# The negated maxima of a softmax as extra rows of a product: keys copied a second time

**Profiler page.** One profiled execution on the slowest core, in us unless ns is written; L12 is line 12 of the kernel. 1 busy time (PEld: TensorE's weight loads), 2 busy tenths in 40 slices (PEclk: granted clock), 3 DMA queues, 4 the chain that ended last, 5 costly groups with the idle time before them and its releaser, 6 DMA issues.

```text
span 2166.9 us, 37407 instructions
## 1 busy us (share of the span) xinstructions
PE 1915.0 (88%) x12774; PEld 1418.8 (65%) x12886; DVE 1340.1 (62%) x2518; ACT 782.2 (36%) x1411; POOL 776.1 (36%) x544
## 2 busy tenths in 40 slices
PE   5999999999999999999999999866797699995872
PEld 3677777777777777777777777643534467773762
DVE  5676776776776776776667766658614655557104
ACT  3444444444444454454454454302210132221120
POOL 3435535445444544544454454216001000000461
PEclk9999999999999999999999999888898889997776
DMA  7011110111110110011111110110002000003574
GB/s 279 21 42 30 50 41 30 50 41 30 50 41 30 36 54 30 30 50 34 37 40 40 41 39 2 57 34 1 1 0 97 1 1 1 1 1 107 160 236 155
DMA packets 50617, 109.48 MB, mean 51 GB/s; under 512 B 8546, under 2 KB 24251, under 8 KB 49933
## 3 DMA queue, kind: packets, MB, share of 16 engines
q1 hardware_dynamic: 47500, 100.63, 14.2%
q0 software_dynamic: 3072, 8.26, 1.2%
HBM read 96.42 MB, written 12.58 MB: 50 GB/s over the span
## 4 chain that ended last, share of the span: by engine, by line
PE 71%; DVE 13%; issue 8%; ACT 3%; POOL 2%; DMA 2%; DVEq 0%; ACTq 0%; POOLq 0%; SPq 0%
PE psum L667 9%; PE psum L691 8%; PE psum L571 6%; PE psum L572 6%; PE psum L573 6%; PE psum L532 5%; PE psum L685 4%; PE psum L615 4%; PE psum L662 3%; PE psum L948 3%; DVE arena L1450 2%; PE psum L878 2%; PE psum L1090 2%; DVE keys_parts L1489 2%; POOL arena L2032 2%
## 5 line engine op out<-in xcount | busy, mean ns | idle before, releaser
L2018 POOL TENSOR_TENSOR arena<-arena 128x1024 f32<-128x1024 f32 x144 | 347.8, 2415 | 165.3 <-ACT arena L1197 164.7
L1450 DVE TENSOR_REDUCE arena<-psum 128x1 f32<-128x512 f32 x400 | 270.2, 687 | 152.6 <-PE psum L615 146.7
L667 PE MATMUL psum<-q_hi,keys_parts 128*128 128x256 f32 (+1 forms) x832 | 291.1, 374 | 0.0
L1197 ACT ACTIVATE arena<-psum 128x512 f32<-128x512 f32 (+1 forms) x416 | 240.4, 595 | 127.4 <-PE psum L667 102.2
L1184 ACT ACTIVATE arena<-arena 128x256 f32<-128x256 f32 (+1 forms) x209 | 87.3, 418 | 524.5 <-DVE arena L1507 524.5
L691 PE MATMUL psum<-arena 128*128 128x256 f32 (+1 forms) x832 | 235.2, 405 | 0.0
L667 PE MATMUL psum<-q_lo,keys_parts 128*128 128x256 f32 (+1 forms) x832 | 213.0, 278 | 0.0
L2007 POOL TENSOR_TENSOR arena<-arena 128x256 f32<-128x256 f32 (+1 forms) x176 | 130.0, 739 | 198.9 <-DVE arena L1512 198.6
L615 PE MATMUL psum<-keys_parts,q_max 128*128 128x512 f32 (+1 forms) x528 | 198.2, 406 | 3.0 <-DVE arena L1450 2.6
L1489 DVE TENSOR_TENSOR keys_parts<-arena,keys_parts 64x512 fp32r<-64x512 f32 (+1 forms) x272 | 155.2, 570 | 67.7 <-ACT keys_parts L1147 63.6
L571 PE MATMUL psum<-w_hi,ctx_hi 128*128 128x512 f32 (+1 forms) x418 | 187.2, 448 | 3.0 <-ACT keys_parts L1147 3.0
(11 more groups left out here) (283 smaller groups left out, 3508.2 us busy)
## 6 DMA issues: line engine op xcount, KB each, us to landing
arena<-in_ctxT SPq DMA_DIRECT2D x48, 512.0 KB, 4.4
arena<-in_ctx SPq DMA_DIRECT2D x48, 512.0 KB, 3.6
arena<-in_w_gu SPq DMA_DIRECT2D x16, 768.0 KB, 6.6
expert_rows<-zeros SPq DMA_DIRECT2D x8, 768.0 KB, 9.3
arena<-in_w_dn SPq DMA_DIRECT2D x16, 384.0 KB, 6.0
arena<-expert_rows SPq DMA_DIRECT2D x8, 768.0 KB, 5.5
arena<-in_w_q SPq DMA_DIRECT2D x1, 2048.0 KB, 8.1
arena<-in_w_o SPq DMA_DIRECT2D x1, 2048.0 KB, 14.6
```

The source lines that it names most:

```text
L667: mm = nc.tensor.matmul(sbank[0:n, c, g * 4 * S:(g + 1) * 4 * S], keys_parts[:, 2 * c + g, t * P:t * P + n], part[:, 2 * c + g].rearrange( ...
L1197: nc.scalar.activation(PT[t % 2][0:n, c], sbank[0:n, c], ACT.Exp).then_inc(s["exp_done"], 1)
L1450: ins = nc.vector.tensor_reduce(maxq[:, u:u + 1, q], bank[:, 0:n], AX, ALU.max)
L2018: nc.gpsimd.tensor_tensor(accP[0:n], accP[0:n], PT[t % 2][0:n], ALU.add).then_inc(s["acc_done"], 1)
```

**Old kernel.**

| what | value |
|---|---|
| median of three runs | 2175.77 us |
| the profiled execution | 2168.67 us, its span 2166.9 us |
| TensorE busy | 1915.0 us, 88% of the span |
| TensorE weight loads | 1418.8 us, 65% |
| VectorE busy | 1340.1 us, 62% |
| ScalarE, GpSimd busy | 782.2 us, 776.1 us (36% each) |
| DMA | 109.48 MB, mean 51 GB/s |
| mean granted TensorE clock | 0.923 of full speed |

**Reference program.**

```python
# layer 0 cross attention: 16 heads of 16, B = 16, S = 64, T = 1601
Q = layernorm(x) @ Wq.T + bq
K = ctx @ Wk.T + bk
V = ctx @ Wv.T + bv
scores = einsum('bhsd,bhtd->bhst', Q, K) / sqrt(16)
attn = softmax(scores, axis=-1)              # exp(score - row maximum) / sum
x = x + einsum('bhst,bhtd->bhsd', attn, V) @ Wo.T + bo
# then: self attention, ffn (layer 0); linear cross attention, self attention, ffn (layer 1)
```

**Modification.** The bf16 product with `mdiag` goes. A second tensor of the keys, `keys_max`, has the high parts in partitions 0 to 63 and, in partitions from 64 on, constant rows of zeros and ones. It is the stationary of the product with `q_lo`, whose partitions 64 to 79 (tiles 0 to 7) and 96 to 111 (tiles 8 to 12) receive the negated maxima. The high parts are copied there by DMA from `keys_parts`, two DMAs a chunk. To make room, `mdiag` and parts of the weights leave, and the tensors `rows`, `w_kv1`, `w_r1`, `w_s1`, `w_sd1`, `w_o0` and a tile of zeros share the space of `keys_max` and are loaded or filled behind the loop; the DMAs of zeros to DRAM move behind it, too.

```diff
+MAX_AT = (64, 96)
...
+        with ExitStack() as loop_only:
+            keys_max = loop_only.enter_context(nc.sbuf_tensor("keys_max", [P, HQ, TP], F32R))
+        after_loop = sb("after_loop", [P, HQ * TP])
+        at_rows = d["rows"].shape[0]
+        at_r1 = at_rows + KVH1 * KC * 2 * HD1
+        at_s1 = at_r1 + KC * E1
+        at_sd1 = at_s1 + KC * 2 * SI1
+        rows = after_loop[:, 0:at_rows]
+        w_kv1 = after_loop[:, at_rows:at_r1].rearrange("p (h c e) -> p h c e", h=KVH1, c=KC)
+        w_r1 = after_loop[:, at_r1:at_s1].rearrange("p (c e) -> p c e", c=KC)
+        w_s1 = after_loop[:, at_s1:at_sd1].rearrange("p (c e) -> p c e", c=KC)
+        w_sd1 = after_loop[0:I1, at_sd1:at_sd1 + SI1 // I1 * D].rearrange("p (c e) -> p c e", c=SI1 // I1)
+        at_o0 = at_sd1 + SI1 // I1 * D
+        w_o0 = after_loop[:, at_o0:at_o0 + KC * D].rearrange("p (c e) -> p c e", c=KC)
+        no_rows = after_loop[:, at_o0 + KC * D:at_o0 + KC * D + D]
...
-            pe.wait_ge(pads_ready, 4)
+            pe.wait_ge(pads_ready, 2)
...
                 def scores(t):
 
-                    if t == PHASE:
-                        pe.wait_ge(s["mdiag_ready"], 1 + 2 * b + 2)
                     if t == 0:
-                        pe.wait_ge(s["mdiag_ready"], 1 + 2 * b + 1)
                         pe.wait_ge(s["q_ready"], 1 + b + 1)
-                        pe.wait_ge(s["ql_ready"], 1 + b + 1)
+                    if t % 4 == 0:
+                        pe.wait_ge(km2_ready[t // 4], 32 * (b + 1))
                     n = tile_rows(t)
+                    used = MAX_AT[1] if t < PHASE else P
                     for c in range(KC):
 
                         pe.wait_ge(s["exp_done"], 1 + 2 * CT * b + (2 * t - 1 + c if t else 0))
-                        nc.tensor.matmul(sbank[0:n, c], ones_bf[:, 0:n],
-                                         mdiag[t // PHASE][:, 4 * c:4 * c + 4, :].rearrange("p a b -> p (a b)"), start=True, stop=False,
-                                         skip_group_check=True)
                         for g in range(2):
-                            for part in (q_hi, q_lo):
-                                mm = nc.tensor.matmul(sbank[0:n, c, g * 4 * S:(g + 1) * 4 * S], keys_parts[:, 2 * c + g, t * P:t * P + n],
-                                                      part[:, 2 * c + g].rearrange("p h q -> p (h q)"), start=False, stop=(part is q_lo),
-                                                      skip_group_check=True)
+                            nc.tensor.matmul(sbank[0:n, c, g * 4 * S:(g + 1) * 4 * S], keys_parts[:, 2 * c + g, t * P:t * P + n],
+                                             q_hi[:, 2 * c + g].rearrange("p h q -> p (h q)"), start=(g == 0), stop=False,
+                                             skip_group_check=True)
+                        if c == 0 and t == 0:
+                            pe.wait_ge(s["ql_ready"], 1 + b + 1)
+                            pe.wait_ge(s["mdiag_ready"], 1 + 2 * b + 1)
+                        if c == 0 and t == PHASE:
+                            pe.wait_ge(s["mdiag_ready"], 1 + 2 * b + 2)
+                        for g in range(2):
+                            mm = nc.tensor.matmul(sbank[0:n, c, g * 4 * S:(g + 1) * 4 * S], keys_max[0:used, 2 * c + g, t * P:t * P + n],
+                                                  q_lo[0:used, 2 * c + g].rearrange("p h q -> p (h q)"), start=False, stop=True,
+                                                  skip_group_check=True)
                         mm.then_inc(s["st_filled"], 1)
...
-            for part in mdiag:
-                nc.vector.memset(part, 0.0).then_inc(pads_ready, 1)
...
             landing("ln0", xnT)
+            for cut, head in ((slice(0, PHASE * P), MAX_AT[0] // HD), (slice(PHASE * P, TP), MAX_AT[1] // HD)):
+                nc.vector.tensor_copy(keys_max[S:P, :, cut],
+                                      blockmask[S:P, head, 0:1].unsqueeze(1).to_broadcast([S, HQ, cut.stop - cut.start])).then_inc(pads_ready, 1)
+            nc.vector.tensor_copy(q_lo[S:P].rearrange("p g h q -> p g (h q)"),
+                                  zeros[S:P].unsqueeze(1).to_broadcast([S, HQ, D])).then_inc(pads_ready, 1)
...
-                nc.vector.tensor_tensor(mdiag[phase][0:2 * PAIRS], bank[0:2 * PAIRS, 0:P].unsqueeze(1).to_broadcast([2 * PAIRS, PAIRS, P]),
+                lines = q_lo[MAX_AT[phase]:MAX_AT[phase] + 2 * PAIRS].rearrange("p g (e h) q -> p (g e) (h q)", e=2)
+                nc.vector.tensor_tensor(lines, bank[0:2 * PAIRS, 0:P].unsqueeze(1).to_broadcast([2 * PAIRS, PAIRS, P]),
                                         pairmask[:].unsqueeze(2).to_broadcast([2 * PAIRS, PAIRS, P]), ALU.mult).then_inc(s["mdiag_ready"], 1)
...
-                maxima_on_diagonal(b, "diagA", 0, 1 + 2 * CT * b + 2 * PHASE)
+                maxima_on_diagonal(b, "diagA", 0, 1 + 2 * CT * (b + 1))
...
             loop_is_over(dve)
+            dve.wait_ge(loads["rows"], 16)
...
-                nc.gpsimd.tensor_tensor(q_lo[:], q_full[:], q_hi[:].bitcast(F32), ALU.subtract).then_inc(s["ql_ready"], 1)
+                nc.gpsimd.tensor_tensor(q_lo[0:S], q_full[0:S], q_hi[0:S].bitcast(F32), ALU.subtract).then_inc(s["ql_ready"], 1)
...
+            nc.gpsimd.memset(no_rows, 0.0).then_inc(zeros_again, 1)
+            pool.wait_ge(loads["rows"], 16)
...
-            sp.dma_start(rows[:], d["rows"].partition_broadcast(P)).then_inc(loads["rows"], 16)
+            sp.dma_start(bo_row[:], d["rows"][ROW["L0_xattn_bo"]:ROW["L0_xattn_bo"] + D].partition_broadcast(P)).then_inc(loads["bo"], 16)
             for q in range(CQ):
                 load_ctx_rows(0, q)
             load("w_v1", w_v1[:])
-            load("w_o0", w_o0[:])
-
-            sp.wait_ge(const_steps.sem, CONSTANTS)
-            for name, dst in (("w_r1", w_r1), ("w_s1", w_s1), ("w_sd1", w_sd1)):
-                load(name, dst[:])
+
+            def again(b, q):
+
+                n = even(chunk_cols(q))
+                at = slice(512 * q, 512 * q + n)
+                sp.wait_ge(s["kt_ready"], 1 + 2 * CQ * b + 2 * q + 2)
+                for u in range(2):
+                    sp.dma_start(keys_max[0:S, u::2, at].bitcast(F32), keys_parts[S * u:S * u + S, u::2, at].bitcast(F32)).then_inc(km2_ready[q], 16)
+
             for q in range(2, CQ):
                 sp.wait_ge(s["cl_ready"], 1 + q - 1)
                 load_ctx(0, q)
-            for i in range(NT):
-                sp.dma_start(y_of_tile[i][0:K1].rearrange("k p d -> p k d"), zeros[:].unsqueeze(1).to_broadcast([P, K1, D])).then_inc(zeroed, 16)
+            for q in range(CQ):
+                again(0, q)
...
-                for q in range(CQ):
-                    next_tiles(q)
-                    if q + 2 < CQ:
-                        next_chunk(q + 2)
+                next_tiles(0)
+                next_chunk(2)
+                next_tiles(1)
+                again(b + 1, 0)
+                next_chunk(3)
+                next_tiles(2)
+                again(b + 1, 1)
+                next_tiles(3)
+                again(b + 1, 2)
+                again(b + 1, 3)
 
             sp.wait_ge(s["ch_ready"], 1 + CQ * B)
             for q in range(CQ):
                 sp.sem_inc(ctxT_ready[q], 16)
+            sp.wait_ge(s["st_filled"], 1 + 2 * CT * B)
+            load("w_o0", w_o0)
             loop_is_over(sp)
+            sp.dma_start(rows, d["rows"].partition_broadcast(P)).then_inc(loads["rows"], 16)
             for name, dst in (("w_a0", w_a0), ("w_oa0", w_oa0), ("w_lora", w_lora), ("w_g0", w_g0), ("w_u0", w_u0), ("w_d0", w_d0),
                               ("w_bg0", w_bg0), ("w_bu0", w_bu0), ("w_bd0", w_bd0), ("w_x1", w_x1), ("w_ox1", w_ox1)):
                 load(name, dst)
+            for name, dst in (("w_r1", w_r1), ("w_s1", w_s1), ("w_sd1", w_sd1)):
+                load(name, dst)
+            sp.wait_ge(zeros_again, 1)
+            for i in range(NT):
+                sp.dma_start(y_of_tile[i][0:K1].rearrange("k p d -> p k d"), no_rows.unsqueeze(1).to_broadcast([P, K1, D])).then_inc(zeroed, 16)
```

More of the change, by code:

```diff
@@ L36 @@
 CONSTANTS = POOL_CONSTANTS + 4
-ARENA = 35072
+ARENA = 33024
 SUMS = CT - 1
@@ L54 @@
 RDEN_AT = 2 * G1 * TOK + 5 * 512
-W1A = KC * H1 * HD1 + KVH1 * KC * 2 * HD1 + H1 * D
+W1A = KC * H1 * HD1 + H1 * D
 BLOCKS = SLOTS // P
@@ L152, in perceiver @@
         cols = sb("cols", [P, d["cols"].shape[1]])
-        rows = sb("rows", [P, d["rows"].shape[0]])
         kv_sum = sb("kv_sum", [P, KC, B, P])
         k_sum = sb("k_sum", [P, KC, B])
-        w_o0 = sb("w_o0", [P, KC, D])
         w_v1 = sb("w_v1", [P, KC, D])
@@ L160, in perceiver @@
         groupmask = sb("groupmask", [P, 4])
-        w_r1 = sb("w_r1", [P, KC, E1])
-        w_s1 = sb("w_s1", [P, KC, 2 * SI1])
-        w_sd1 = sb("w_sd1", [I1, SI1 // I1, D])
         halfmask = sb("halfmask", [P, 2])
         iota = sb("iota", [P, E1])
-        zeros = sb("zeros", [P, D])
         rowid = sb("rowid", [P, 1])
```

(23 more changed lines are left out.)

**Effect.** The edit saved 3.0% of the run time.

The changed kernel takes 2106.45 us in the median of four runs (2100.36 to 2115.68), against 2175.39 us for the kernel before. The ratio is 0.9696, with a 95% interval of 0.9643 to 0.9749: it is faster by 69 us, where 2092 us, 83 to 84 us less, were forecast. The profiled execution took 2112.26 us, its span is 2110.1 us.

The account below looks back on a forecast made before the run. TensorE was taken to bound the kernel where the change acts. The sum 2175.8 - 96 (products) + 8 (waits) + 5 (row biases) gave 2093 us; 2092 us was predicted, range 2078 to 2112 us.

Parts of the forecast that it names:

- The mechanism of the forecast: In the loop, where TensorE is busy 97% and 98%, a matmul leaving its order gives back about its pace.
- The price of the product: In the loop, the product of ones with the maxima holds TensorE 0.23 us; 416 of them make 96 us.
- The clock, which was to stay at 0.96: TensorE's clock is at 0.96 and should stay there; no time was added for it.
- The waits for other engines: At the turn of a batch, TensorE's short waits on unshortened chains take back 8 us, half a microsecond a batch.
- The copies of the keys: DMAs in the loop, engines busy 13%, each chunk copied several tiles before use: counted as nothing.
- The fills of constant rows: On VectorE, some 6400 elements a partition; should hide in the 16.25 us in which TensorE projects the queries.
- The load of the row biases: Behind the loop, VectorE waits for this 0.9 MB load: about 5 us added ahead of the 1.43 us of bias adds.

Follow-up runs that it names:

- both edits: Changed kernel with VectorE's low part of the context cut to 64 of 512 columns and five unused products at each batch turn: 2075.97 us, ratio 0.9605.

**Why the predicted gain came out high by a sixth.**

The forecast was 2092 us, 83 to 84 us less than before; the kernel takes 2106.45 us, 69 us less. The mechanism of the forecast held, and the time lies inside its range, but three terms of its sum were off by 4 to 10 us each, all in one direction.

**The main cause.** The time fell because one bf16 product of 512 columns per bank, 416 in all, left the order of an engine that was busy for 97% of the loop. With a product of that size put back into the changed kernel, its time was 0.9987 (0.9961 to 1.0014) of the kernel before, and a batch took 82.25 us instead of 78.51 us. With the product alone taken from the kernel before, a batch took 78.25 us and the time was 2090.36 us, 0.9656 of the kernel before. No run shows anything else in the change that shortens the kernel.

**The price of the product** was put at 0.23 us, 96 us in all. It came out at 0.22 us, 90 us in all. TensorE's busy time fell from 80.30 to 74.92 us a batch, 5.38 us, although the half clock cost 0.2 us more. Without that it is 5.6 us for 26 products. The changed kernel with the product put back gives the same 5.6 us. The Trainium skill ("TensorE: Matmul & The Clock Gate", Part 1) states 215.7 ns from start to start for 512 columns at the full clock. The chain of this trace shows 0.23 us in the loop, among products that each load new weights, and 5.6 us for 26 products, 0.22 us each, lies next to the page's figure.

**The clock, which was to stay at 0.96, is the first step that failed.** It went to 0.95 in the stretches from 600 to 1200 us. Around the wait of TensorE at each turn of a batch, products take 0.43 instead of 0.23 us until the clock comes back. TensorE had half the clock for 6.2 us a batch before and for 7.0 us after. It was busy for 5.5 and 6.0 us of that, so the half clock cost 0.2 us a batch more, 4 us in all. Against the changed kernel with the product put back (4.2 us busy at half clock) it is 0.9 us a batch, so this price depends on the kernel that one compares with. With five unused products in the idle time at the turn, 2.7 us a batch at half clock were left and the batch fell from 78.51 to 77.71 us. The Trainium skill (same page, Part 1) says that the half rate is what an idle TensorE gets and that activity releases it. The trace agrees in that less idle time brought less of the half clock. But in the kernel before the clock was down for the eight products ahead of the wait (1.77 us for 1.14 us), so this wait alone does not explain it.

**The waits for other engines, put at 8 us, are the second, and the larger.** TensorE's idle time rose from 2.47 to 3.59 us a batch (length of a batch less busy time), 1.1 us or 18 us in all. The estimate looked only at the turn. But at tiles 8 and 12 a chain of VectorE, ScalarE's exponential and copy, and VectorE's low part of the context runs beside TensorE. In the changed kernel TensorE waits there for 0.26 and 0.50 us a batch; in the kernel before neither wait is listed, and with the product alone taken from it both are there. So they come from the missing columns: the chain does not get shorter when TensorE does, and it now ends behind it. With that low part cut to 64 columns of 512, both waits vanished and the batch took 76.91 us; with both edits 76.58 us. Of the 0.36 us that are left of the rise, 0.17 us are the longer wait at the turn (1.04 to 1.21 us in the mean); the rest was not placed.

A batch is thus shorter by 5.6 us for the products, less 0.2 us for the clock and 1.1 us for the waits, 4.3 us, 68 us in 16 batches. These terms add up by the way they are worked out, as a batch is busy and idle time; what tests them are the runs with the product, the idle time and the low part changed.

**The copies of the keys, counted as nothing,** show no cost. They landed in 5.1 us in the median, no wait between 300 and 1200 us names them, and the loop without them (the product taken from the kernel before) is as long within what the clock explains.

**The fills of constant rows** were to hide behind the projection of the queries, and did: the first product of the keys started at 40.1 us, before at 40.9 us.

**The load of the row biases, put at 5 us,** stood in the chain for 4.25 us. With the wait moved to the first use it was gone from the chain, and the stretch up to the experts was 3.4 us shorter.

**What stays open.** In the two profiled executions the part behind the loop grew by 10.2 us: 4.6 us up to the experts, nearly all of it that load, and 5.6 us in the last stage, whose code is the same. There the experts' products run at either clock. The answer on their line, before and in the changed kernel:

```profile
L1090 PE MATMUL psum<-arena x512: 219/248/368, 2019.1 to 2124.6; 128*96 128x64 f32 x171
```

```profile
L1106 PE MATMUL psum<-arena x512: 219/248/422, 1956.7 to 2066.8; 128*96 128x64 f32 x171
```

From their first start to the end it was 147.8 us and 153.4 us. It was 142.9 us in the kernel before without the product, 148.2 us with a product put back, and 156.6 us with the wait for the row biases moved, where the median duration is 367 ns. In the changed kernel with the idle time at the turn filled, with VectorE's low part cut short, and with both it was 157.4, 150.5 and 148.0 us. So this stage alone differs by 14 us between executions. All six executions with the changed kernel's part behind the loop took 148.0 us or more, and the two with that of the kernel before 147.8 us or less; the longer ones had half the clock for longer (105 us of it in the changed kernel, 89 us in the kernel before). That points to a cost of the change there, but one execution of each kernel does not show it.

**What to carry to other kernels.**

A product taken out of the order of a saturated TensorE gives its pace, less what the other engines' chains take back: here 5.6 us a batch became 4.3 us. Before the sum is made, look for the places where another engine's chain ends just ahead of TensorE (a busy share of 97% hides them), and take off what the chain sticks out by once TensorE is ahead. Count the clock over the whole loop and not only in the products behind a wait. A load that moves behind a loop is better waited for by its first reader than at the end of the loop; here that took 4.25 us out of the chain, though no gain in time was shown.

**What the runs showed of the hardware.**

The half clock at the turns repeated with the batch: 5, 3, 10, 6 slow products over four batches in the kernel before, and 10 in every one of 15 batches after, all 78.5 us long. With only the wait behind the loop moved, the first turns had 0, 4, 5 and 0 slow products, and most of the rest 10. So a kernel can be held at the long case nearly from end to end, as the changed one was in its profiled execution. The length of the loop body may decide how much of the slow clock it meets; no run here tests that.

VectorE's subtraction took 0.69 us in the median for 64 columns of two halves and 1.54 us for 512, so that cutting it to an eighth took away little more than half.
